# Row maxima and scores of attention in 64-row tiles of two heads, with the mask added by matmuls

### What is the reference?

```python
# x: (2, 1024, 128); 16 heads of size 8; 16 experts of 64, top 2, and a shared one of 256
x = x + 0.5 * ffn(layernorm(x))
q, k, v = heads(xn @ Wq + bq), heads(xn @ Wk + bk), heads(xn @ Wv + bv)   # xn = layernorm(x)
scores = einsum('bhqd,bhkd->bhqk', q, k) / SCALE
scores = where(causal_mask, -1e12, scores)
x = x + (softmax(scores, -1) @ v) @ Wm + bm
x = x + 0.5 * ffn(layernorm(x))
```

### What was edited?

Six of the nine products of parts are kept: 48 rows, padded with two shift rows and more to a group of 64. Two heads of a group stand in the two halves of the 128 partitions, so `Qs` and `Ks` have one column block for a pair of heads. One turn of maxima now covers two heads: two matmuls of 48 rows, one in each half, into two PSUM banks, and for a diagonal turn four more that add the mask from an identity and a mask in 64-row pieces. VectorE then reads both banks with one reduction, without a mask. The transposed scores are one matmul a head, with the heads in the order 0, 2, 1, 3, and turns of maxima between them. There is room in SBUF for the stacks of both batches. The rows are written to device memory already doubled (12 stores a chunk in place of 4), their padding too, and a stack is one load. The stacks of the first batch are all loaded ahead of the first shift rows, and the second shift rows' DMA stands before the last chunk's stores. The early turns are nine in place of eighteen.

```diff
-ROWS = 9 * HS
+PRODUCTS = [(0, 0), (0, 1), (1, 0), (1, 1), (0, 2), (2, 0)]
+GROUP = P // 2
+PAIRS = HQ // 2
+ROWS = len(PRODUCTS) * HS
...
-HALF0 = [(0, h, i, 0) for i in range(TC) for h in range(HQ)]
-HALF1 = [(1, h, i, p) for i in range(TC) for h in range(HQ) for p in range(2)]
-OLD = 5
-TURNS = HALF0[:OLD] + ["max1"] + HALF0[OLD:] + HALF1[:2] + ["max0"] + HALF1[2:]
+HALF0 = [(0, p, i, 0) for i in range(TC) for p in range(PAIRS)]
+HALF1 = [(1, p, i, piece) for i in range(TC) for p in range(PAIRS) for piece in range(2)]
+OLD = 2
+TURNS = HALF0[:OLD] + ["max1"] + HALF0[OLD:] + HALF1[:1] + ["max0"] + HALF1[1:]
...
-O_BANK, A_BANKS, ST_BANKS = 0, (1, 2, 3, 4), (5, 6, 7)
+O_BANK, A_BANKS, ST_BANKS = 0, ((1, 2), (3, 4)), (5, 6, 7)
...
+HEADS = (0, 2, 1, 3)
...
-    two = [(NCH - 2, 9)] + [(NCH - 1, f) for f in (1, 3, 5, 7, 8, 9)]
-    one = [(NCH - 1, f) for f in (0, 2, 4, 6)]
-    places = sorted([(b, half) for b in two for half in range(2)] + [(b, 0) for b in one])
-    return dict(zip(places, EARLY_KS, strict=True))
+    places = [(2, 0), (2, 1), (3, 0), (4, 0), (5, 0), (6, 0), (7, 0), (8, 0), (9, 0)]
+    return dict(zip((((NCH - 1, f), half) for f, half in places), EARLY_KS, strict=True))
...
-        Qs = sb("Qs", [P, NQ, CB, HQ, CH], BF16)
-        Ks = sb("Ks", [P, NQ, CB, HQ, CH], BF16)
+        Qs = sb("Qs", [P, B, NQ, CB, PAIRS, CH], BF16)
+        Ks = sb("Ks", [P, B, NQ, CB, PAIRS, CH], BF16)
...
-                for n in range(NQ):
-
-                    sp.dma_start(parts[k // CB, k % CB, n, :, :, :, :, :].rearrange("s a d h t -> (d h) (s a) t"),
-                                 qp[k % 2][n * HQ * HS:(n + 1) * HQ * HS, :, :, :].rearrange("p s a t -> p (s a) t"))\
-                        .then_inc(parts_stored, 16)
+                for w in range(2):
+                    for x, product in enumerate(PRODUCTS):
+                        sp.dma_start(rows[w, k // CB, k % CB, :, :, x * HS:(x + 1) * HS, :, :]
+                                     .rearrange("n g d p t -> (n g) (d p) t"),
+                                     qp[k % 2][:, w, product[w], :]).then_inc(parts_stored[k], 16)
...
             load_stack(0, 0, (1,))
-
-            load_stack(0, 1, range(CB))
+            for n in range(1, NQ):
+                load_stack(0, n, range(CB))
             load_shift(0, 0)
             store_parts(CB)
+            load_shift(0, 1)
             store_parts(CB + 1)
-            load_shift(0, 1)
-            load_stack(0, 2, range(CB))
-            sp.wait_ge(parts_stored, NCH * NQ * 16)
...
-                half, h, i, piece = turn
-                w = CH if half > piece else (i + 1) * P
-                pe.matmul(ps[:, bank, 0:w], Qs[:, n, half, h, i * P:(i + 1) * P], Ks[:, n, piece, h, 0:w],
-                          start=True, stop=True).then_inc(a_psum, 1)
+                half, p, i, piece = turn
+                diag = half == piece
+                w = (i + 1) * P if diag else CH
+                for g in range(2):
+                    r = g * GROUP
+                    ins = pe.matmul(ps[:, banks[g], 0:w], Qs[r:r + ROWS, b, n, half, p, i * P:(i + 1) * P],
+                                    Ks[r:r + ROWS, b, n, piece, p, 0:w], start=True, stop=not diag)
+                if diag:
+                    for x in range(2):
+                        for g in range(2):
+                            r = g * GROUP
+                            ins = pe.matmul(ps[:, banks[g], i * P + x * GROUP:w], eye2[r:r + GROUP, x, :],
+                                            mask2[r:r + GROUP, x, x * GROUP:P], start=False, stop=x == 1)
+                ins.then_inc(a_psum, 1)
...
-                pe.matmul(ps[:, st_bank(i), 0:w],
-                          Ks[:, n, j // TC, h, (j % TC) * P:(j % TC + 1) * P],
-                          Qs[:, n, cc, h, CH - w:CH], start=True, stop=True).then_inc(st_psum, 1)
+                r = slice(g * GROUP, g * GROUP + SHIFT + 2)
+                pe.matmul(ps[:, st_bank(i), 0:w], Ks[r, b, n, j // TC, p, (j % TC) * P:(j % TC + 1) * P],
+                          Qs[r, b, n, cc, p, CH - w:CH], start=True, stop=True).then_inc(st_psum, 1)
...
-                if half > piece:
-                    dve.reduce_max(dst, ps[:, bank, :], AX.X).then_inc(a_done, 1)
-                else:
-                    w = (i + 1) * P
-
-                    dve.tensor_tensor_reduce(out=ps[:, bank, 0:w], in0=ps[:, bank, 0:w], in1=mask[:, CH - w:CH], scale=1.0,
-                                             scalar=-3e38, op0=ALU.add, op1=ALU.max, accum_out=dst).then_inc(a_done, 1)
+                half, p, i, piece = turn
+                w = (i + 1) * P if half == piece else CH
+                dst = m2[:, N % 2, p:HQ:PAIRS, i, piece] if half else mmx[:, N % 2, 0, p:HQ:PAIRS, i]
+                dve.reduce_max(dst, ps[:, banks[0]:banks[1] + 1, 0:w], AX.X).then_inc(a_done, 1)
```

More of the change, by code:

```diff
@@ L87, in cost @@
     def cost(turn):
-        half, h, i, piece = (0, 0, 0, 0) if isinstance(turn, str) else turn
-        return 150 + (CH if half > piece else (i + 1) * P)
+        if isinstance(turn, str):
+            return 500
+        half, p, i, piece = turn
+        return 100 + 2 * (CH if half > piece else (i + 1) * P)
     slots = [(u, h) for u in range(NU) for h in range(HQ)]
@@ L142, in st_bank, with banks_of @@
     return ST_BANKS[i % len(ST_BANKS)] if i < NLAST else LAST_BANKS[(i - NLAST) % len(LAST_BANKS)]
[L145 to L149, removed]
+def banks_of(a):
+    return EARLY_BANKS if a < EARLY_TURNS else A_BANKS[a % len(A_BANKS)]
 def turns_before(a):
-    if a < EARLY_TURNS:
-        return a - 1 if a > TWO_FROM else a
-    return max(EARLY_TURNS, a - len(A_BANKS) + 1)
+    return a if a < EARLY_TURNS else max(EARLY_TURNS, a - len(A_BANKS) + 1)
 def macaron(nc, x_in, w_gate, w_up, w_down, w_route, Wq, bq, Wk, bk, Wv, bv, Wm, bm, out):
@@ L190, in macaron @@
         neg_half = sb("neg_half", [P, TC])
-        mask = sb("mask", [P, CH], BF16)
+        mask = sb("mask", [P, P], BF16)
+        eye2 = sb("eye2", [P, 2, P], BF16)
+        mask2 = sb("mask2", [P, 2, P], BF16)
         st = sb("st", [P, 2, TC, 6])
@@ L240, in macaron @@
         wr_in = spare0[:, 3 * EH:3 * EH + NR]
-        spare = [oT[:, 1 - b, :, :].rearrange("p n t -> p (n t)") for b in range(2)]
+        spare = [oT[:, b, :, :].rearrange("p n t -> p (n t)") for b in range(2)]
         qf = [v[:, 0:2 * CH].rearrange("p (s t) -> p s t", s=2) for v in spare]
@@ L247, in macaron @@
         ps = ctx.enter_context(nc.psum_tensor("ps", [P, 8, CH], F32))
-        parts = nc.dram_tensor("parts", [B, CB, NQ, 2, 3, HS, HQ, CH], BF16, kind="Internal").ap()
+        rows = nc.dram_tensor("rows", [2, B, CB, NQ, 2, GROUP, PAIRS, CH], BF16, kind="Internal").ap()
         out_v = out.rearrange("(n p) d -> p n d", p=P)
@@ L287, in macaron @@
         v_ready = sem("v_ready")
-        parts_stored = sem("parts_stored")
-        stack_loaded = [sem(f"stack_loaded{n}") for n in range(NQ)]
+        parts_stored = [sem(f"parts_stored{k}") for k in range(NCH)]
+        stack_loaded = [[sem(f"stack_loaded{c}{n}") for n in range(NQ)] for c in range(CB)]
+        pieces_loaded = sem("pieces_loaded")
         shift_loaded = [sem(f"shift_loaded{h}") for h in range(2)]
@@ L327, in _ @@
             sp.wait_ge(pads_done, 1)
-            for stack, value in ((Qs, 0), (Ks, 1)):
-                sp.dma_start(stack[ROWS:P, :, :, :, :].rearrange("r n c h t -> r (n c h) t"),
-                             pads[:, value, :].unsqueeze(1).broadcast_to([P - ROWS, NQ * CB * HQ, CH])).then_inc(pads_loaded, 16)
+            for w in range(2):
+                sp.dma_start(rows[w, :, :, :, :, ROWS:, :, :].rearrange("b c n g r p t -> (b c n g) (r p) t"),
+                             pads[:, w, :].unsqueeze(1).broadcast_to([B * CB * NQ * 2, PAIRS * (GROUP - ROWS), CH]))\
+                    .then_inc(pads_loaded, 16)
@@ L332, in store_parts @@
+            sp.wait_ge(sel_done, 1)
+            sp.wait_ge(mask_done, 1)
+            for src, dst in ((identb, eye2), (mask, mask2)):
+                for g in range(2):
+                    sp.dma_start(dst[g * GROUP:(g + 1) * GROUP, 0, :], src[0:GROUP, :]).then_inc(pieces_loaded, 16)
+                    sp.dma_start(dst[g * GROUP:(g + 1) * GROUP, 1, :], src[GROUP:P, :]).then_inc(pieces_loaded, 16)
             def store_parts(k):
                 sp.wait_ge(part2_ready, k + 1)
-                for n in range(NQ):
-                    sp.dma_start(parts[k // CB, k % CB, n, :, :, :, :, :].rearrange("s a d h t -> (d h) (s a) t"),
-                                 qp[k % 2][n * HQ * HS:(n + 1) * HQ * HS, :, :, :].rearrange("p s a t -> p (s a) t"))\
-                        .then_inc(parts_stored, 16)
+                for w in range(2):
+                    for x, product in enumerate(PRODUCTS):
+                        sp.dma_start(rows[w, k // CB, k % CB, :, :, x * HS:(x + 1) * HS, :, :]
```

(92 more changed lines are left out.)

21 lines of the change are left out of this document (9 added, 12 removed).

### What does the profiler show before the change?

How to read it: one execution, slowest core, us unless ns; L and a number is a source line. 1 busy time by engine, 2 the same in 40 slices (tenths; PEclk the granted TensorE clock), 3 DMA queues, 4 the chain that set the end, 5 groups by cost and what they waited for, 6 DMA issues and landing times.

```text
span 507.7 us, 8282 instructions
## 1 busy us (share of the span) xinstructions
PE 467.3 (92%) x2680; PEld 247.0 (49%) x2680; DVE 395.3 (78%) x1247; ACT 321.7 (63%) x689; POOL 185.9 (37%) x195
## 2 busy tenths in 40 slices
PE   1699999999968999999999999999998999999995
PEld 0377666666633333333333333333343777777773
DVE  2959767779777999999998999989735677686853
ACT  5364676564645677777777777777687646555542
POOL 6655545535373203031212212030312445454554
PEclk9999999999998899999999999999999999999998
DMA  9750000402411531103030300000000000000000
GB/s 254 171 131 1 1 2 0 110 1 74 129 31 33 138 114 40 58 11 87 1 97 1 98 0 4 0 2 2 3 1 0 1 1 3 0 23 21 1 21 21
DMA packets 18031, 21.38 MB, mean 42 GB/s; under 512 B 2692, under 2 KB 15428, under 8 KB 17988
## 3 DMA queue, kind: packets, MB, share of 16 engines
q1 hardware_dynamic: 17988, 20.86, 15.5%
HBM read 12.79 MB, written 4.19 MB: 33 GB/s over the span
## 4 chain that ended last, share of the span: by engine, by line
PE 70%; DVE 14%; ACT 6%; issue 4%; POOL 4%; DMA 1%; POOLq 0%; DVEq 0%; ACTq 0%
PE ps L919 13%; PE ps L906 11%; PE ps L887 11%; PE ps L727 6%; PE ps L729 6%; PE ps L728 6%; DVE m L1193 3%; PE ps L787 3%; PE ps L771 3%; PE ps L784 2%; PE ps L785 2%; DVE ps L1197 2%; POOL hl L445 2%; ACT pr L706 2%; ACT xn L504 2%
## 5 line engine op out<-in xcount | busy, mean ns | idle before, releaser
L706 ACT ACTIVATE pr<-ps 128x512 f32<-128x512 f32 (+3 forms) x384 | 159.4, 496 | 55.5 <-PE ps L906 55.5
L445 POOL TENSOR_TENSOR hl<-pr,hh 128x512 fp32r<-128x512 f32 x80 | 103.4, 1294 | 105.3 <-ACT hh L547 105.2
L1197 DVE CUSTOM_DVE_ANT_0 ps<-ps,mask 128x128 f32<-128x128 f32 (+3 forms) x256 | 121.4, 500 | 6.2 <-PE ps L887 5.2
L887 PE MATMUL ps<-Ks,Qs 128*128 128x512 bf16 (+3 forms) x384 | 117.0, 333 | 9.6 <-DVE m L1193 3.9
L906 PE MATMUL ps<-Qs,Ks 128*128 128x512 bf16 (+3 forms) x384 | 115.1, 332 | 1.0
L485 POOL TENSOR_SCALAR_AFFINE_SELECT pr<-pr 128x512 f32<-128x512 f32 x64 | 42.2, 659 | 180.4 <-ACT pr L706 180.4
L1193 DVE TENSOR_REDUCE m<-ps 128x1 f32<-128x512 f32 x128 | 87.6, 685 | 14.8 <-PE ps L887 14.8
L1110 DVE TENSOR_TENSOR pr<-ps,pr 128x512 f32<-128x512 f32 x80 | 55.1, 688 | 54.3 <-ACT pr L517 46.4
L517 ACT ACTIVATE pr<-ps 128x512 f32<-128x512 f32 x80 | 47.7, 596 | 59.5 <-PE ps L729 58.6
L919 PE MATMUL ps<-pr,Vs 128*9 128x512 f32 (+3 forms) x768 | 79.9, 488 | 2.4 <-ACT pr L706 1.8
L906 PEld LDWEIGHTS ps<-Qs,Ks 128*128 128x128 bf16 x384 | 35.7, 98 | 83.8 <-ACT pr L706 69.9
(11 more groups left out here) (127 smaller groups left out, 593.5 us busy)
## 6 DMA issues: line engine op xcount, KB each, us to landing
Qs<-parts SPq DMA_DIRECT2D x16, 288.0 KB
Ks<-parts SPq DMA_DIRECT2D x48, 96.0 KB
parts<-oT SPq DMA_DIRECT2D x16, 192.0 KB, 3.3
Qs<-pads SPq DMA_DIRECT2D x1, 1792.0 KB
Ks<-pads SPq DMA_DIRECT2D x1, 1792.0 KB
out_dram<-x SPq DMA_DIRECT2D x4, 256.0 KB, 2.3
x<-in_x SPq DMA_DIRECT2D x1, 768.0 KB, 10.2
oT<-in_w_gate SPq DMA_DIRECT2D x1, 640.0 KB, 5.0
```

Source lines behind the costliest of these rows:

```text
L445: pool.tensor_tensor(hl[:, g % 2, :], hid_h[:, g % 2, :], hh[:, g % 2, :].bitcast(F32), ALU.subtract)\
L706: act.activation(pr[:, U % NPB, h, 0:w], ps[:, st_bank(i), 0:w], ACT.Exp).then_inc(exp_done, 1)
L887: pe.matmul(ps[:, bank, 0:w], Qs[:, n, half, h, i * P:(i + 1) * P], Ks[:, n, piece, h, 0:w], start=True, stop=True).then_inc(a_psum, 1)
L1197: dve.tensor_tensor_reduce(out=ps[:, bank, 0:w], in0=ps[:, bank, 0:w], in1=mask[:, CH - w:CH], scale=1.0, scalar=-3e38, op0=ALU.add, op1=A ...
```

### How long did it take before?

| what | value |
|---|---|
| median of three runs | 510.2 us |
| the profiled execution's own time | 509.43 us |
| its span in the trace | 507.7 us |
| PE busy | 467.3 us (92%), 2680 matmuls |
| DVE busy | 395.3 us (78%) |
| ACT busy | 321.7 us (63%) |
| POOL busy | 185.9 us (37%) |
| `scores_t` matmuls (L906) | 384, 115.1 us busy, mean 332 ns |
| `a_turn` matmuls (L887) | 384, 117.0 us busy, mean 333 ns |
| `pv` matmuls (L919) | 768 records, 79.9 us busy |
| masked maxima (L1197) | 256, 121.4 us busy, mean 500 ns |
| unmasked maxima (L1193) | 128, 87.6 us busy, mean 685 ns |
| exponentials (L706) | 384, 159.4 us busy, mean 496 ns |

### What was predicted before the run?

PE was taken to bound attention, VectorE close behind. Seven groups at 2.6 us less give 18 us, fewer reductions at the start of attention 3 to 4 more: 488 us predicted, range 475 to 502.

### Faster or slower?

New time over old: 0.9947, so faster.

The changed kernel takes 507.38 us (median of seven runs, 506.49 to 508.47) against 510.2 us (median of seven, 509.24 to 511.19): a ratio of 0.9947, 95% interval 0.9932 to 0.9962. It is faster by 0.5%, where 4% was forecast. The profiled execution took 507.79 us, with a span of 506.0 us and a mean granted clock of 0.973. In all that follows, ratios and their intervals leave out runs that took over 1.5% more than the fastest run of the same kernel.

A forecast was written before the change was run, and what follows sets the result against it.

The forecast's parts named there:

- Where the change acts and what bounds it: Attention stage, about 172 to 362 us, seven loops: PE bounds, busy 49.4 of 50 us, VectorE close behind at 46.4.
- Row tiles run beside each other: Maxima's matmuls in attention: two 64-row tiles expected to overlap as column tiles do, 7.7 us a group falling to about 3.9.
- The sums of the engines' own work: Per attention group: PE left near 24 us; VectorE's reductions 23 us in place of 27, near 23.5 with the shifts.
- The mask's 3 us: Maxima in attention: the mask now costs TensorE 64 short accumulating matmuls a group, some 3 us.
- both engines end near 24, and with only two buffers in place of four I take 24.5 us a group: Attention loops: PE and VectorE both near 24 us a group, taken as 24.5 in place of about 27.
- the forecast 2.6 us a group: Seven attention loops: each group shorter by 2.6 us, 18 us less for the kernel.
- 3 to 4 us at the start of attention: Between 150 and 175 us, where DVE is busy 21.2 of 25: fewer reductions give 3 to 4 us more.
- The other end, row tiles not side by side, about 530 us: Attention: without overlap PE keeps 27 us a group plus 3 for the mask; kernel about 530 us; chance of slower 0.07.

### Why was the prediction wrong?

The cause stated outright: the change took 3.8 us a group of the maxima's matmuls, 0.8 of the transposed scores and 1.8 of VectorE off the chain of the attention stage, but 4.8 us of ScalarE came onto it, and 1.1 us of issue and of the product with `Vs`. TensorE issues scores, maxima and the product with `Vs` in one fixed order, with few PSUM buffers (three score banks for four heads, two pairs for maxima). So it stands at one engine's buffers while the other engine waits for it. A group of four heads went from 27.64 to 27.12 us, with TensorE busy 24.84, VectorE 23.15 and ScalarE 21.02 us of it: no engine is full.

- **Where the change acts and what bounds it: right for the kernel before.** TensorE was busy 27.32 of a group's 27.64 us. The group's length had been put at 27 us.
- **Row tiles run beside each other: right.** In 105 of the 192 pairs of maxima matmuls, one in each half of the partitions, the second starts 3 or 4 ns behind the first, and a pair of 512 columns then takes 0.39 us with its latency, as one alone does. The Trainium skill, "TensorE: Matmul & The Clock Gate", section "Part 3: Packing small matmuls — row/col tiling", gives a start distance of about 4 ns between tiles; the trace agrees. With both heads in the same half a group at the full clock took 29.22 us in place of 27.12.
- **The sums of the engines' own work: VectorE's right, TensorE's added up wrongly.** VectorE was put at 23.5 us and is busy 23.15. TensorE was put near 24, but the terms named for it (27, less 3.8 for the maxima and 1 for the transposed scores, plus 3 for the mask) give 25.2; it is busy 24.84. With 25.2 us a group the same reasoning gives about 13 us less for the kernel in place of 18, and 3.6 came. The mask's 3 us were too much: it has 3.2% of a group's chain, 0.9 us, and without its matmuls TensorE was busy 1.38 us less and a group 0.47 us shorter.
- **The step that failed: "both engines end near 24, and with only two buffers in place of four I take 24.5 us a group".** It took the longer of two sums as the group's length, with half a microsecond for the buffers, and left out ScalarE (21.0 us busy) and the order. Cuts of one engine's work in the changed kernel came back only in part: VectorE's reductions halved, 9.1 us less busy, gave 0.81 us a group; the exponentials halved, 6.9 us less busy, gave 0.95; no mask, 1.4 us less busy, gave 0.47. Only the product with `Vs`, which stands once a unit (one block of 128 keys for the four heads, twelve in a group) between the waits for both engines, gave back most of what it lost: with half its columns left out, 3.8 us less busy, a group took 23.95 us (-3.17), and only then did VectorE lead the chain, with 65.5%. Of the forecast 2.6 us a group, 0.52 came: 7 x 0.52 = 3.6 us in place of 18.
- **The loop through ScalarE alone does not explain it.** That loop is: a unit's first exponential, its fourth score matmul, which needs the bank that this exponential frees, the product with `Vs`, the next unit's first score matmul. Maxima turns moved ahead of the fourth score matmul made a group 0.74 us longer, since their wait for VectorE then delayed that matmul. The product cut in two halves made a group 0.62 us longer, with TensorE busy 0.79 us more. A fourth score bank, paid for with one of two maxima pairs and with reductions quartered, gave groups of 30.7 us and more. The chain shows waits at both sets of buffers; how much three score banks cost by themselves, or two pairs in place of four single banks, no run shows.
- **3 to 4 us at the start of attention: mis-sized.** The first exponential came 0.85 us later (165.80 for 164.95) and the first group was 1.75 us shorter, 0.9 in all. TensorE ran at half clock there for 6.8 + 6.8 us after the change and for 6.8 + 3.4 before it, and for 6.8 us near 21 us, where it had not before; the second chunk of the first feed-forward part already came 0.65 us late.
- **The other end, row tiles not side by side, about 530 us.** The row tiles did run side by side. With that taken away a group at the full clock took 29.22 us, near the 30 that this end implied, but the kernel took 583.5 us in one run and 603.7 to 604.0 in three. In the profiled one TensorE ran at half clock for 116 us on end.
- **In the profiled execution** one more stretch at half clock, 6.8 us inside the fourth group, cost 2.43 us (29.55 for 27.12). Over the runs the mean clock is 0.973 to 0.983 after, and 0.977 to 0.990 in those runs of the kernel before whose clock is on record, so this explains little of the gap to the forecast.

### What carries over to other kernels?

Where one engine serves two others in a fixed order through a few buffers, the longest sum of work is a floor and not a forecast. Follow one period of the chain through every wait, also those for engines that are not full, and ask which of them closes the loop once the full one is relieved. Here the instruction that stands once a unit between both waits gave back 3.17 of the 3.8 us that it lost, while work removed beside it gave back a tenth to a third (0.81 of 9.1 us, 0.95 of 6.9, 0.47 of 1.4). Work added beside it cost more than that: 2.1 us of 3.0. Moving that instruction, or what stands next to it, within the same order may only move the wait.

### What did the runs show of the hardware?

- A kernel with less for TensorE to do can lose by it. Without the mask matmuls a group at the full clock was 0.47 us shorter, yet the kernel was 7.2 us longer than with them (514.55 for 507.38). In the two profiles the attention stage began 2.6 us later (168.39 for 165.80) and took 226.8 us for 223.1; from 169 us on TensorE fell to half clock in it seven times, and once with the mask. In the changed kernel and in the one without masks TensorE was busy 5.79 of 6.80 and 5.52 of 6.80 us ahead of such a fall. Each pair of rows below is the stretch ahead of a fall and the stretch at half clock:

```profile
253.60:260.40 6.80, 5.79 (x69) 2.09 (x63) 5.20 (x7) 5.38 (x15) 1.34 (x3) 1.00 0.00 1
260.40:267.20 6.80, 6.69 (x37) 1.54 (x36) 4.58 (x6) 3.39 (x7) 0.00 (x0) 0.50 0.49 155
```

```profile
257.70:264.50 6.80, 5.52 (x51) 1.59 (x48) 5.43 (x7) 5.60 (x16) 1.27 (x3) 1.00 0.01 3
264.50:267.90 3.40, 3.13 (x17) 0.75 (x17) 1.83 (x3) 1.09 (x3) 0.00 (x0) 0.51 0.80 241
```

- Half clock can also last under nearly unbroken work: with all maxima in one 64-row tile TensorE was busy 114.92 of 116.00 us at a granted clock of 0.50. What begins or ends such a stretch no run here shows.
- A product with `Vs` in four column tiles costs more than its columns: halving 384 columns brought it from 0.76 to 0.44 us, not 0.38, so about 0.12 us doesn't go with the columns. The Trainium skill, "TensorEngine Tiling (Array Packing)", section "Key Properties", says that a change of tiling mode drains the engine; the rows agree with such a cost, but no run separates it from others.
